# A tuned self-attention kernel: transfers spread over two issuing engines, centring one step later, a product with its stride in PSUM

**Trace summary.** How to read it: one execution, slowest core, us unless ns; L and a number is a source line. 1 busy time by engine, 2 the same in 40 slices (tenths; PEclk the granted TensorE clock), 3 DMA queues, 4 the chain that set the end, 5 groups by cost and what they waited for, 6 DMA issues and landing times.

```text
span 929.7 us, 14500 instructions
## 1 busy us (share of the span) xinstructions
PE 835.9 (90%) x3789; PEld 673.7 (72%) x3789; DVE 830.8 (89%) x908; ACT 697.9 (75%) x1005; POOL 689.6 (74%) x325
## 2 busy tenths in 40 slices
PE   1057999999999999999999999999999999999985
PEld 1045877777787777787877777778777777787874
DVE  7979989999999899999998999999889999999971
ACT  1058877888787778887877788878777888887761
POOL 0015887878777788787877788878788888787884
PEclk9999999999999999999999999999999999999997
DMA  9927798888888888888888888888888888888884
GB/s 342 409 73 175 187 225 215 220 203 232 220 211 223 215 216 218 204 230 222 212 222 213 214 219 206 230 218 213 218 212 216 211 216 224 219 217 221 206 220 123
DMA packets 82685, 201.96 MB, mean 217 GB/s; under 512 B 28912, under 2 KB 29424, under 8 KB 82672
## 3 DMA queue, kind: packets, MB, share of 16 engines
q1 hardware_dynamic: 81408, 201.54, 83.2%
q10 hardware_dynamic: 1264, 0.27, 0.1%
HBM read 50.60 MB, written 16.91 MB: 73 GB/s over the span
## 4 chain that ended last, share of the span: by engine, by line
issue 20%; DVE 16%; DMA 16%; SPq 15%; PE 14%; POOL 12%; ACT 6%; DVEq 1%; ACTq 0%; POOLq 0%
DMA pt_raw<-turned 13%; SPq L195 13%; POOL pt_low L288 10%; PE value_sums L624 5%; DVE neg_max L474 5%; DVE turned L485 5%; DVE value_sums L498 3%; POOL u_low L278 2%; ACT probs L390 2%; ACT pt_high L383 2%; PE scores L601 2%; PE scores L603 2%; PE scores L602 2%; DVE stats L432 2%; ACT u L355 2%
## 5 line engine op out<-in xcount | busy, mean ns | idle before, releaser
L288 POOL TENSOR_TENSOR pt_low<-pt_raw,pt_high 128x1024 fp32r<-128x1024 f32 x256 | 613.9, 2407 | 164.4 <-ACT pt_high L383 119.7
L390 ACT ACTIVATE probs<-scores,neg_max 128x1024 f32<-128x1024 f32 x256 | 286.2, 1118 | 114.3 <-DVE neg_max L474 109.8
L485 DVE STREAM_TRANSPOSE turned<-probs 128x1024 f32<-128x1024 f32 x256 | 315.6, 1233 | 37.1 <-DMA pt_raw<-turned 37.1
L474 DVE TENSOR_REDUCE neg_max<-scores 128x1 f32<-128x1024 f32 x256 | 308.6, 1205 | 17.1 <-PE scores L603 16.9
L383 ACT CAST pt_high<-pt_raw 128x1024 fp32r<-128x1024 f32 x256 | 266.9, 1043 | 34.9 <-DMA pt_raw<-turned 34.8
L601 PE MATMUL scores<-u_high,y_high 128*128 128x512 f32 x512 | 210.5, 411 | 17.2 <-ACT probs L390 14.7
L602 PE MATMUL scores<-u_low,y_high 128*128 128x512 f32 x512 | 200.5, 392 | 0.0
L603 PE MATMUL scores<-u_high,y_low 128*128 128x512 f32 x512 | 200.2, 391 | 0.0
L624 PE MATMUL value_sums<-pt_high,v_high 128*128 128x512 f32 x512 | 139.2, 395 | 7.9 <-ACT pt_high L383 7.9
L624 PE MATMUL value_sums<-pt_high,v_low 128*128 128x512 f32 x512 | 138.5, 394 | 0.0
L624 PE MATMUL value_sums<-pt_low,v_high 128*128 128x512 f32 x512 | 136.6, 389 | 0.0
(11 more groups left out here) (61 smaller groups left out, 509.6 us busy)
## 6 DMA issues: line engine op xcount, KB each, us to landing
pt_raw<-turned SPq DMA_DIRECT2D x1024, 128.0 KB, 2.8
turned<-in_x SPq DMA_DIRECT2D x32, 512.0 KB, 8.8
x_in<-in_x SPq DMA_DIRECT2D x32, 512.0 KB, 6.2
inv_rows<-inverses SPq DMA_DIRECT2D x64, 256.0 KB, 3.9
out_dram<-x_in SPq DMA_DIRECT2D x32, 512.0 KB, 3.6
inverses<-inv_sum SPq DMA_DIRECT2D x64, 2.0 KB, 3.5
w_in<-in_w_kqv ACTq DMA_DIRECT2D x1, 192.0 KB, 4.2
wp_in<-in_w_proj ACTq DMA_DIRECT2D x1, 64.0 KB, 5.2
```

The lines of the kernel that those rows point to most:

```text
L288: nc.gpsimd.tensor_tensor(slab(pt_low[:, buf, a]), pt_raw[:, a, :], slab(pt_high[:, buf, a]).bitcast(F32), ALU.subtract).then_inc(pt_low_r ...
L390: nc.scalar.activation(probs[:, j % PROBS, :], scores[j % 2][:, :], ACT.Exp, bias=neg_max[:, s:s + 1], scale=1.0, accum_out=row_sum[:, s:s ...
L474: nc.vector.tensor_reduce(neg_max[:, j % SMALL:j % SMALL + 1], scores[j % 2][:, :], axis=AX.X, op=ALU.max, negate=True).then_inc(max_ready, 1)
L485: nc.vector.transpose(turned[:, buf, :, :, t, :].rearrange("p q m i -> p m q i"), probs[:, j % PROBS, :].rearrange("p (m q j) -> p m q j", ...
```

**Old kernel.**

| quantity | value |
|---|---|
| time of the profiled execution | 931.55 us |
| its span | 929.7 us |
| TensorE matmuls busy | 835.9 us (90%) |
| VectorE busy | 830.8 us (89%) |
| ScalarE busy | 697.9 us (75%) |
| GpSimd busy | 689.6 us (74%) |
| share of the sync engine's queue in the time of the 16 DMA engines | 83.2% |

**Task.**

```
mean = jnp.mean(x, axis=(0, 2, 3), keepdims=True)
var = jnp.var(x, axis=(0, 2, 3), keepdims=True)
t = (x - mean) * jax.lax.rsqrt(var + EPS)
t = t * gamma[None, :, None, None] + beta[None, :, None, None]
t = t.reshape(B, C, H * W).transpose(0, 2, 1)
kqv = t @ W_kqv.T + b_kqv
q, k, v = jnp.split(kqv, 3, axis=-1)
s = jnp.einsum('bnc,bmc->bnm', q, k) / scale
attn = jax.nn.softmax(s, axis=-1)
o = jnp.einsum('bnm,bmc->bnc', attn, v)
o = o @ W_proj.T + b_proj
o = o.transpose(0, 2, 1).reshape(B, C, H, W)
return o + x
```

**Modification.** The sync engine keeps the moves (and the loads ahead of the loop). ScalarE issues the two transfers of the inverses, the stores of the outputs and the reloads, each at a fixed step after the step's exponentials. Centring and what follows from it on ScalarE stand one step later. The product with the inverse row sums goes through the elements in the order of the row (`a i t`), so the row is read at consecutive addresses and the stride lies in the accesses to PSUM.

```diff
--- before.py
+++ after.py
@@ -24,9 +24,11 @@
 SLAB_LAG = 7
 PV_LAG = SLAB_LAG + GROUP + 1
 OUT_LAG = PV_LAG + GROUP
+INV_STORE_LAG, INV_SPREAD_LAG = GROUP + 1, GROUP + 5
+STORE_LAG, RELOAD_LAG = OUT_LAG + 1, OUT_LAG + 3
 BLOCK = 32
 BLOCKS = P // BLOCK
-CENTRE_STEPS, HIGH_STEP, LOW_STEP = (0, 1), 2, 3
+CENTRE_STEPS, HIGH_STEP, LOW_STEP = (1, 2), 3, 3
 V_STEPS, V_HIGH_STEPS, V_LOW_STEPS = (3, 4), (4, 5), (4, 5)
 Y_STEPS, Y_HIGH_STEPS, Y_LOW_STEPS = (5, 6), (6, 7), (6, 2)
 SMALL = 8
@@ -113,6 +115,7 @@
 
         weights_in = sem("weights_in")
         sp_waits = sem("sp_waits")
+        act_waits = sem("act_waits")
         ident_zeroed = sem("ident_zeroed")
         ident_ready = sem("ident_ready")
         setup_matmul = sem("setup_matmul")
@@ -176,12 +179,6 @@
                              x_v[:, bass.ds(2 * pair + parity, 1), :].rearrange("p b t -> p (b t)"),
                              ).then_inc(x_ready[parity], 16)
 
-            def store(pair, parity):
-
-                sp.wait_ge(out_ready, (2 * pair + parity + 1) * GROUPS)
-                sp.dma_start(out_v[:, bass.ds(2 * pair + parity, 1), :].rearrange("p b t -> p (b t)"),
-                             x_in[:, bass.ds(x_slot(pair, parity), TOKENS)]).then_inc(out_stored[parity], 16)
-
             def move(group, buf, a):
 
                 if a == 0:
@@ -196,36 +193,9 @@
                                  turned[a * BLOCK:(a + 1) * BLOCK, buf, q].rearrange("p m t i -> p (m t i)"),
                                  ).then_inc(moved[a], 16)
 
-            def store_inverses(group, g):
-
-                sp.wait_ge(inv_ready, group + 1)
-                sp.sem_inc(sp_waits)
-                slot = g % (INVERSES // GROUP) * GROUP
-                sp.dma_start(inverses[g % 2], inv_sum[:, slot:slot + GROUP]).then_inc(inv_stored[g % 2], 16)
-
-            def spread_inverses(group, g):
-
-                sp.wait_ge(inv_stored[g % 2], (group - g % 2) * 8 + 16)
-                sp.sem_inc(sp_waits)
-
-                after(sp, scaled_ready, group - 1)
-                sp.sem_inc(sp_waits)
-                row = inverses[g % 2].rearrange("p t -> (p t)").partition_broadcast(P)
-                sp.dma_start(inv_rows[:, g % 2, :], row).then_inc(inv_spread[g % 2], 16)
-
-            def moves(group, g, reload=None, first=False):
+            def moves(group, buf):
                 for a in range(BLOCKS):
-                    move(group, g % 2, a)
-                    if a == 1 and not first:
-                        spread_inverses(group - 1, (g - 1) % PAIR_GROUPS)
-                    if a == 1 and reload:
-                        reload()
-                store_inverses(group, g)
-
-            def reload(pair, parity):
-
-                sp.wait_ge(out_stored[parity], 16 * pair + 16)
-                load(pair + 2, parity)
+                    move(group, buf, a)
 
             for rnd in range(STAT_ROUNDS):
                 for k in range(STAT_SLOTS):
@@ -241,24 +211,11 @@
             sp.wait_ge(x_ready[1], 16)
             load(1, 1)
 
-            for g in range(PAIR_GROUPS - 1):
-                moves(g, g, first=(g == 0))
-
-            with sp.Fori(1, PAIRS - 1) as pair:
-                first = (pair - 1) * PAIR_GROUPS + (PAIR_GROUPS - 1)
-                for parity in range(2):
-                    moves(first + parity * GROUPS, (parity * GROUPS - 1) % PAIR_GROUPS)
-                    store(pair - 1, parity)
-                    moves(first + (parity * GROUPS + 1), parity * GROUPS, lambda: reload(pair - 1, parity))
-            for parity in range(2):
-                last = (PAIRS - 1) * PAIR_GROUPS - 1 + parity * GROUPS
-                moves(last, (parity * GROUPS - 1) % PAIR_GROUPS)
-                store(PAIRS - 2, parity)
-                moves(last + 1, parity * GROUPS)
-            moves(PAIRS * PAIR_GROUPS - 1, PAIR_GROUPS - 1)
-            spread_inverses(PAIRS * PAIR_GROUPS - 1, PAIR_GROUPS - 1)
-            for parity in range(2):
-                store(PAIRS - 1, parity)
+            for g in range(PAIR_GROUPS):
+                moves(g, g % 2)
+            with sp.Fori(1, PAIRS) as pair:
+                for g in range(PAIR_GROUPS):
+                    moves(pair * PAIR_GROUPS + g, g % 2)
 
             for parity in range(2):
                 sp.wait_ge(out_stored[parity], 16 * PAIRS)
@@ -390,7 +347,60 @@
                 nc.scalar.activation(probs[:, j % PROBS, :], scores[j % 2][:, :], ACT.Exp, bias=neg_max[:, s:s + 1],
                                      scale=1.0, accum_out=row_sum[:, s:s + 1]).then_inc(exp_ready, 1)
 
+            def store_inverses(group, g):
+
+                act.wait_ge(inv_ready, group + 1)
+                act.sem_inc(act_waits)
+
+                after(act, inv_spread[g % 2], (group - g % 2) * 8)
+                act.sem_inc(act_waits)
+                slot = g % (INVERSES // GROUP) * GROUP
+                act.dma_start(inverses[g % 2], inv_sum[:, slot:slot + GROUP]).then_inc(inv_stored[g % 2], 16)
+
+            def spread_inverses(group, g):
+
+                act.wait_ge(inv_stored[g % 2], (group - g % 2) * 8 + 16)
+                act.sem_inc(act_waits)
+
+                after(act, scaled_ready, group - 1)
+                act.sem_inc(act_waits)
+                row = inverses[g % 2].rearrange("p t -> (p t)").partition_broadcast(P)
+                act.dma_start(inv_rows[:, g % 2, :], row).then_inc(inv_spread[g % 2], 16)
+
+            def store(pair, parity):
+
+                act.wait_ge(out_ready, (2 * pair + parity + 1) * GROUPS)
+                act.sem_inc(act_waits)
+                act.dma_start(out_v[:, bass.ds(2 * pair + parity, 1), :].rearrange("p b t -> p (b t)"),
+                              x_in[:, bass.ds(x_slot(pair, parity), TOKENS)]).then_inc(out_stored[parity], 16)
+
+            def reload(pair, parity):
+
+                act.wait_ge(out_stored[parity], 16 * pair + 16)
+                act.sem_inc(act_waits)
+                act.dma_start(x_in[:, bass.ds(x_slot(pair, parity), TOKENS)],
+                              x_v[:, bass.ds(2 * pair + (4 + parity), 1), :].rearrange("p b t -> p (b t)"),
+                              ).then_inc(x_ready[parity], 16)
+
+            def transfers(pair, j, last):
+                event = lagged(pair, j, INV_STORE_LAG)
+                if event:
+                    store_inverses(event[0] * PAIR_GROUPS + event[1], event[1])
+                event = lagged(pair, j, INV_SPREAD_LAG)
+                if event:
+                    spread_inverses(event[0] * PAIR_GROUPS + event[1], event[1])
+                event = lagged(pair, j, STORE_LAG)
+                if event and event[1] % GROUPS == GROUPS - 1:
+                    store(event[0], event[1] // GROUPS)
+                event = lagged(pair, j, RELOAD_LAG)
+                if event and event[1] % GROUPS == GROUPS - 1 and not last:
+                    reload(event[0], event[1] // GROUPS)
+
             def step(pair, j, last=False):
+                compute(pair, j, last)
+                transfers(pair, j, last)
+
+            def compute(pair, j, last):
                 batch, parity, r = pair * 2, j // TILES, j % TILES
                 for a in range(BLOCKS):
                     event = lagged(pair, j, SLAB_LAG + a)
@@ -494,8 +504,8 @@
                 dve.wait_ge(value_sums_ready, group + 1)
                 dve.wait_ge(inv_spread[g % 2], (group - g % 2) * 8 + 16)
 
-                sums = value_sums[g % 2].rearrange("p (a t i) -> p a t i", a=BLOCKS, t=GROUP)
-                nc.vector.tensor_tensor(sums, sums, inv_rows[:, g % 2, :].rearrange("p (a i t) -> p a t i", a=BLOCKS, t=GROUP),
+                sums = value_sums[g % 2].rearrange("p (a t i) -> p a i t", a=BLOCKS, t=GROUP)
+                nc.vector.tensor_tensor(sums, sums, inv_rows[:, g % 2, :].rearrange("p (a i t) -> p a i t", a=BLOCKS, t=GROUP),
                                         ALU.mult).then_inc(scaled_ready, 1)
 
             def output(group, pair, parity, half):
```

**Estimate beforehand.** TensorE, busy 128.98 of 133 us, was taken to set the pace, leaving at most about 25 us to win. A little over half of that, 15 us off, gave 917 us, range 900 to 934.

**Effect.** Faster: a run takes 1.1% less time than it did.

The changed kernel took 921.35 us (median of six executions, 914.44 to 926.26) beside 930.14 us (927.92 to 934.33, six) for the kernel before on the same chip. The ratio is 0.9894 with a 95% interval of 0.9848 to 0.994. The executions of the changed kernel lie 11.8 us apart, those before 6.4 us, and the profiled one (914.44 us, span 912.6 us) is the fastest of its six, so its rows flatter the change by about 7 us.

What follows compares the result with a forecast made beforehand.

Steps and rivals of the forecast that it cites:

- its own time: VectorE's product with the inverse row sums: 0.7 us instead of 1.08, 0.38 us less 64 times, 24 us of VectorE.
- only what stands in TensorE's gaps: Of the 24 us saved on VectorE's product, only the part standing in TensorE's idle gaps was to count.
- The step that failed: VectorE's transpose waits 23.7 us in 500 for moves sharing a queue; a queue for moves alone should remove most.
- The step on the centring: ScalarE's 13.8 us wait in 500 for the reload delays exponentials, TensorE waits 14.2; centring later should remove most of the first.
- The price on ScalarE: Six issues a batch at about 0.45 us each, 2.7 us, against some 5 us of ScalarE idle in a batch.
- strongest way to the other side: Issues and waits hold ScalarE's exponentials up 0.6 us a batch more than is won: 950 us; slower overall had 0.20.
- The ceiling of 25 us: TensorE's idle 4.02 us in 133, 3.0%, over some 830 us of steady work: at most about 25 us to win.
- the three terms: Centring a step later, a queue for moves alone and VectorE's faster product, together expected to bring 15 us off.

**Why the prediction was right in its total and wrong in most of its path.**

**The main cause of the measured gain is VectorE's product with the inverse row sums, and of it the one that runs in step 4 of each batch.** With the product's order alone changed the kernel went from 931.65 to 920.06 us (ratio 0.988); with all of the change except the product it took 927.93 us (0.9967, interval 0.9928 to 1.0005). The whole change gave 0.9894 (930.14 to 921.35 us). The operation went from 1.08 to 0.69 us. That its own time was forecast as 0.7 us from the neighbouring output sum (0.75 us) was right. The Trainium skill, "SBUF — State Buffer", section "Door 1: The DMA port swizzle", gives a reason: SBUF is read in lines of 16 bytes, and each access that crosses to a new line pays. The old order stepped through the row by four float32 values, 16 bytes, at each element, the new order reads it in one run, and the measured times agree. The stride of 128 bytes that the new order puts into PSUM, read and written, shows little price: an operation on 512 contiguous elements that reads PSUM and writes SBUF took 0.65 us, 0.04 us less.

**How much of the 25 us of VectorE's work counts.** The prediction said: only what stands in TensorE's gaps. What the runs showed is more exact. In step 1 of each batch VectorE waits until the moves (the transfers of the transposed blocks) of the group have landed whose last transpose it made in step 4 of the batch before; this loop of 26.6 us sets the pace. The product of step 4 lies in the loop, the one of step 0 just ahead of the wait. Changed in step 4 alone it gave 10.1 us (924.29 against 934.38 on the same chip, ratio 0.990, interval 0.9864 to 0.9936), in both places 11.6 us (920.06 against 931.65). Half the gain would have been 0.994, just outside the interval.

**The step that failed: a queue for moves alone would take away most of VectorE's waits for them.** They were 23.7 us in 500 (from 300 to 800 us of the trace) before and 25.8 us after. From the transpose of step 4 until VectorE could go on took 15.99 us before and 15.86 after. Two other issues left the sync queue in that stretch, but one move now takes about 2 us to issue instead of 0.6: the 16 issues together went from 9.4 to 10.9 us, and the last of them ended 11.95 us after the transpose before and 11.90 after. The data of the reload still runs at the same time. With the reload in the changed kernel cut to 64 of its 1024 tokens, the issues ended as late (11.79 us), the last move landed 13.98 us after the transpose instead of 15.64, and the ratio to the kernel before fell from 0.9894 to 0.9523 (889.16 against 934.38 us). The Trainium skill, "DMA: Bandwidth & Descriptors", section "Issuing engines are not separate DMA queues", says that transfers of all issuing engines interleave on the same 16 DMA engines, and that issuing from several saves only the time of the issue. The trace agrees that moving the transfers brought nothing more, and here even that time came back in the long issue.

**The step on the centring was right about its own wait, wrong about what follows from it, and worth nothing in time.** The prediction had centring wait for the reload, the exponentials come late for it, and TensorE wait for them. Centring's wait fell from 13.8 to 1.2 us in 500. But with the product alone changed it was still 13.5 us, and that kernel is as fast (920.06 us). And with the product changed, centring a step later and all transfers left on the sync engine, centring did not wait at all, TensorE's wait for the exponentials was 12.8 us in 500 as against 12.9 with the product alone, and the kernel took 920.96 us. A wait of 0.7 us a batch lay beside the loop, not in it. The later step was needed only to pay for the later reload: with centring put back a step in the changed kernel, the wait was 41.3 us in 500 and the kernel 927.89 us (0.9959).

**The price on ScalarE was about right.** Forecast were 2.7 us a batch at 0.45 us an issue; the six issues took 0.34 to 0.37 us each, about 2.2 us. It did not reach the end: the wait of TensorE's weight load for exponentials fell from 14.2 to 5.2 us in 500, while its wait for VectorE's `y_low` rose from 2.7 to 5.9. The prediction's strongest way to the other side, exponentials held up until the kernel takes 950 us, came nearest in single batches: in one the centring waited 1.2 us for its reload and VectorE 3.4 us for moves, and TensorE then stood for 2.3 us.

**The ceiling of 25 us was too low, and TensorE did not set the pace.** The prediction took TensorE for the limit and its idle 3.0% for all that could be won, read from its busy time, 128.98 of 133 us. With the reload cut in the changed kernel, TensorE made 630 matmuls in the same 133 us where it had made 591, 6.6% more, and the kernel was 45 us faster than before (889.16 against 934.38). A matmul's record is some 0.39 us long while the next one starts 0.23 us after it, so short gaps vanish under the overlap. The Trainium skill, "Perfetto Trace Analysis", section "Identifying the Most-Contended Engine", says that busy time of matmuls is a poor measure and that of the weight loads a good one; the trace agrees: weight loads were busy for 104.25 us before and for 111.08 us with the reload cut, 6.6% more. Even then, with TensorE never idle, they were busy for 84% of the time, so it is the ratio of the two that tells the headroom here.

So 917 us was forecast, 15 us off, and 921.35 measured, 8.8 us off. The direction and the product's time were earned. That the total came near was in part luck: the 15 us were a chosen share, a little over half, of a ceiling that was too low, and of the three terms that were to fill it only the product gave anything, by itself 11.6 us.

**What to carry to other kernels.**

Ask for the loop, not for the busiest engine: find the wait that returns once in every period, follow it back to the work that released it, and count only savings between those two points; what stands just ahead of the wait is taken back by it. Before transfers are spread over issuing engines, compare when the last issue ends and when its data lands: here the spreading moved the first by 0.05 us, and a cut reload, which moved the second by 1.7 us, ended the wait. Where an operand is read with a stride of 16 bytes in SBUF, try the order that leaves it contiguous and puts the stride into PSUM.

**What the runs showed of the hardware that was not expected.**

An issue on one engine can hold up one on another. In the changed kernel 30 of the 32 stores of outputs have moves still to be issued behind them. In all 30 the second move that begins after the store takes 1.7 to 2.4 us to issue, where the median move takes 0.59 us; it starts 0.9 to 1.2 us after ScalarE's issue of the store. In the kernel before, with all on one queue, no move of the same groups in the 28 batches of the middle took over 1.1 us. Here two moves of the changed kernel, and ScalarE's issues ahead of them (for the first row: durations in ns, least, median and greatest, then first and last start in us):

```profile
L192 SPq DMA_DIRECT2D pt_raw<-turned x2: 590/1258/1926, 540.5 to 541.1; - x2
```

```profile
538.65 0.35 ACTq L358 DMA_DIRECT2D inverses<-inv_sum  x1
539.21 0.33 ACTq L368 DMA_DIRECT2D inv_rows<-inverses  x1
...
540.01 0.37 ACTq L374 DMA_DIRECT2D out_dram<-x_in  x1
```

It goes with the store and not with the inverses' two transfers, as the second batch of the same kernel shows. There ScalarE issues those two and no store yet, and none of the moves behind them takes over 0.6 us:

```profile
95.17 0.33 ACTq L358 DMA_DIRECT2D inverses<-inv_sum  x1
...
95.69 0.43 ACTq L368 DMA_DIRECT2D inv_rows<-inverses  x1
```

```profile
L192 SPq DMA_DIRECT2D pt_raw<-turned x7: 507/592/598, 97.1 to 101.6; - x7
```

In step 1 of every later batch ScalarE issues the same two without a store; of the 448 moves of the odd groups in the 28 batches of the middle one took 1.5 us and no other over 1.2. With the reload cut the long issue was still there (about 2 us behind each of the 30 stores), so it does not come from the reload's data. What in the store holds the other engine's issue up stays open. (The first batch has no store either, and two of its moves took 1.5 us; the kernel before has one such move there; what these are was not looked at.)

A stall can cost more than itself. In the changed kernel TensorE stood for 2.3 us before 401.4 us, and its granted clock was 0.61 and 0.82 in the next two stretches of 3 us (busy PE, PEld, DVE, ACT, POOL with their counts; clock, DMA share, GB/s):

```profile
395.00:398.00 3.00, 3.00 (x14) 2.47 (x14) 0.82 (x1) 1.36 (x2) 0.61 (x1) 1.00 0.93 215
398.00:401.00 3.00, 1.06 (x9) 0.86 (x7) 3.00 (x4) 1.93 (x4) 2.35 (x1) 1.00 0.97 257
401.00:404.00 3.00, 2.62 (x7) 2.10 (x8) 2.60 (x3) 3.00 (x4) 1.51 (x1) 0.61 0.88 206
404.00:407.00 3.00, 3.00 (x17) 2.57 (x16) 2.75 (x4) 3.00 (x7) 3.00 (x3) 0.82 0.22 51
```

```profile
401.70:405.10 3.40, 3.40 (x9) 2.67 (x8) 2.90 (x3) 3.40 (x5) 2.61 (x2) 0.50 0.78 181
```

Between 401.7 and 405.1 us it was 0.50, the lower of the clock's two levels (1.2 of 2.4 GHz), and TensorE made 9 matmuls in these 3.4 us, where the pace of 611 in 133 us would have made 15 or 16. The changed kernel with centring put back has two such stretches in the middle, at 483.1 and 643.5 us, behind pauses of 2.6 and 2.2 us.

What spreads the changed kernel's executions over 11.8 us stays open, since only one execution of each kernel has a trace. Single waits of 3.4 to 3.6 us for moves stand in it twice (near 317 and 397 us). But with the product put back in it, the executions lie 13.5 us apart, and the longest wait for moves between 100 and 880 us of that trace is 2.5 us on ScalarE and 2.6 us on VectorE; and with the new product, later centring and all transfers on the sync engine there are waits of 3.0 to 3.1 us and only 3.1 us between the executions.
